# Eight of the thirteen score blocks of a cross-attention batch as three fp32r products, with the copies and waits this needs, in a fused Flamingo layer on one core

## The chip, the cores and the metric

The kernel runs on one core of a Trainium2 chip. The metric is the device time of one execution in microseconds (us); lower is better. A core has TensorE (PE, the matrix engine), VectorE (DVE), ScalarE (ACT), GpSimd (POOL) and SyncE (SP, which here only issues transfers). Each engine runs its own instructions strictly in order, and they wait for each other at semaphores. In the tables PEld is the loading of the stationary operand, which overlaps the matmuls.

## What is computed

One layer with two halves. The first is attention from 256 queries over 1601 context rows, for each of 16 batches; the second a mixture of eight experts (top 1) and a shared expert. The change touches the first half alone.

```python
def _L0_xattn_ref(k, v, q, Wk, Wv, bv, Wq, bq, Wo, bo):      # k = v = ctx_1024, q = layernorm(x)
    kp = jnp.einsum('bsd,ed->bse', k, Wk)
    vp = jnp.einsum('bsd,ed->bse', v, Wv) + bv
    qp = jnp.einsum('bsd,ed->bse', q, Wq) + bq
    scores = jnp.einsum('bqd,bkd->bqk', qp, kp) * scale
    probs = jax.nn.softmax(scores, axis=-1)
    ctx = jnp.einsum('bqk,bkd->bqd', probs, vp)
    return jnp.einsum('bqd,ed->bqe', ctx, Wo) + bo
...
x = x + jnp.tanh(g_xattn[0]) * _L0_xattn_ref(ctx_1024, ctx_1024, _layernorm(x), ...)
x = x + jnp.tanh(g_ffn[0]) * _L0_ffn_ref(_layernorm(x), ...)
```

All is float32: x is 16 x 256 x 128, the context 16 x 1601 x 128.

## The kernel before

Wq and Wk are folded into one matrix, Wv and Wo into another, so that raw context is used for scores and for weighting. The 16 batches go through a software pipeline of 16 steps; `step(b)` stands once for each engine and does in one pass: the scores of batch b, the softmax and weighting of batch b-1, the output projection of b-2, the second normalization and routing logits of b-3, the placing and scattering of rows of b-4, and ahead of it the query of b+1 and the input statistics of b+3. Steps 0 to 4 and 13 to 15 are written out, steps 5 to 12 are a loop of two. Behind the steps stand the last weighting, the shared expert and 39 expert tiles, which the change leaves alone. In what follows "step" is one pass, and "step n" the one that makes the scores of batch n.

PE, in its order: score blocks 0 to 12 (`scores` L1134, `scores_last` L1148), each a 128 x 256 product of a context chunk in `ctx_raw` and the query in `q_t`, with pieces of other batches between them (`turn_xn2` L1215, `places` L1202, `logits` L1222, `turn_o` L1186 behind block 6, `turn_x` L1128, `project` L1192 behind block 8, `query` L1133 behind block 9); then `weigh` (L1178), 26 products of 128 x 129, into which `turn_max` (L1160) and `spread` (L1165) are set behind products 8 and 17. Scores stand in PSUM (`ps_s`, six banks of two blocks); bank k is free for the next batch when DVE's `less` k has read it.

DVE: `less_last` (L792) and six `less` (L796) subtract the row maximum, `invert_sums` (L804), then the running maximum of the new scores (`more_tops` L766, `fold_tops` L770, `last_tops` L778 and L781) with `find_top` (L835, L838), `pick_place` (L858), `find_place` (L861, L865, which gives `row_new`) and `result` (L809) between; then `negated_max` (L786), `choose` (L843, L845, L847, L851: the one-hot choice of an expert) and `statistics` of batch b+3 (L751, L757).

ACT: the exponentials (L573), `keep_tops` (L578), `keep_xn2` (L608, L609), `divide_o` (L596: the output of batch b-2 divided by its sums into `o_n`), `keep_o` (L602), `keep_xn_t` (L545), `keep_query` (L550), `normalize` (L556), `spread_diagonal` (L584: the maximum on a diagonal, for `spread`), `keep_less_max` (L590), and in steps 4 to 12 `split_high` (L621: the fp32r part of an expert's weights).

POOL: `scale_rows` (L464 to L472), `keep_xn2_lo` (L442), `scatter` (L482: two transfers of rows whose descriptors POOL makes, which wait for `row_new`), `add_bias` (L456), `reciprocal_std2` (L423 to L430), `reciprocal_std` (L411 to L418), `split_low` (L450).

SP: `load_context` (L287) waits until the scores of batch b-2 are done and issues the transposed context of batch b into `ctx_raw` (L291), then waits for the weighting of b-2 and issues the context rows of b (L274, L275); the loop then issues an expert's weights.

The one matmul that the change replaces in part:

```python
                last = pe.matmul(ps_s[:, c * T * 128:(c + 1) * T * 128], ctx_raw[par][:, c * 128:(c + 1) * 128], q_t[par][:, :],
                                 start=True, stop=True)
```

## Time and profile before

| what | value |
|---|---|
| median of 3 runs | 344.16 us (343.97 to 344.19) |
| the profiled execution | 344.66 us |
| its span in the trace | 342.9 us |
| PE busy | 331.4 us, 97% |
| DVE busy | 255.4 us, 74% |
| ACT busy | 198.2 us, 58% |
| POOL busy | 172.4 us, 50% |
| TensorE clock granted | 0.998 of full speed |

The busy shares are means over parts of the program with different limits: steps 0 to 15 take the first 227 us or so, the experts the rest. The steps can be followed in the chain of work that ended last: where it is all PE, PE sets the time. The profiled execution is 0.50 us above the median, and 1.76 us of it lie outside the span.

### The profile page before, as it was taken

The page shows a single profiled execution, that of the slowest core. Times are in us where ns is not written, and L with a number is a line of the kernel's source. Part 1 is how long each engine was busy: PE and PEld are TensorE (multiplying, and loading weights), DVE is VectorE, ACT ScalarE, POOL GpSimd, SP SyncE. Part 2 cuts the span into 40 slices and gives each one's busy share as a digit, 9 for nine tenths or more (in the row PEclk, how much of TensorE's full clock was granted, in tenths as well). Part 3 has the DMA queues.
Part 4 walks back from the last instruction along what each step waited for, and adds up shares of the span by engine and source line. Part 5 has one row for each costly group of instructions (what it writes and reads, how often), then busy time and mean ns, then how long its engine had stood idle before and what let it go on. Part 6 is the DMA issues. An engine that isn't in the chain of part 4 may idle for free.

```text
span 342.9 us, 8815 instructions
## 1 busy us (share of the span) xinstructions
PE 331.4 (97%) x2328; PEld 296.5 (86%) x2329; DVE 255.4 (74%) x774; ACT 198.2 (58%) x512; POOL 172.4 (50%) x310
## 2 busy tenths in 40 slices
PE   7989999999999999999999999999998999999995
PEld 6779899898998999989989999888786888888884
DVE  2686877978889888888798877974685666676456
ACT  3355765866859658677586674666322554555420
POOL 6332042375665755756557435335740566666742
PEclk9999999999999999999999999999999999999999
DMA  6990624617347165172461642300541233322167
GB/s 210 300 302 8 193 54 139 203 53 239 109 132 230 42 203 164 74 237 79 158 209 41 196 125 85 106 8 17 154 79 46 79 88 86 88 81 77 55 230 268
DMA packets 45611, 44.97 MB, mean 131 GB/s; under 512 B 3088, under 2 KB 40096, under 8 KB 45584
## 3 DMA queue, kind: packets, MB, share of 16 engines
q1 hardware_dynamic: 42736, 39.70, 37.6%
q0 software_dynamic: 2272, 4.67, 4.2%
q10 hardware_dynamic: 576, 0.26, 0.4%
q8 instruction: 13, 0.21, 0.3%
q14 instruction: 14, 0.11, 0.1%
HBM read 36.87 MB, written 7.76 MB: 130 GB/s over the span
## 4 chain that ended last, share of the span: by engine, by line
PE 85%; DVE 5%; issue 3%; POOL 2%; DMA 2%; ACT 1%; DVEq 0%; SPq 0%; POOLq 0%; ACTq 0%
PE ps_o L1178 25%; PE ps_s L1142 23%; PE ps_s L1430 5%; PE ps_s L1400 3%; PE ps_s L1401 3%; PE ps_s L1402 3%; PE ps_s L1415 3%; PE ps_q L1133 2%; PE ps_o L1192 2%; PE ps_q L1222 2%; PE ps_q L1155 2%; DMA sorted_x<-xs,row_new 2%; PE ps_s L1246 2%; DVE probs_t_all L796 2%; PE ps_o L1186 1%
## 5 line engine op out<-in xcount | busy, mean ns | idle before, releaser
L1178 PE MATMUL ps_o<-ctx_rows_all,probs_t_all 128*128 128x129 f32 (+1 forms) x832 | 100.3, 274 | 0.0
L1178 PEld LDWEIGHTS ps_o<-ctx_rows_all,probs_t_all 128*128 128x128 f32 (+1 forms) x832 | 98.1, 191 | 1.7
L1142 PE MATMUL ps_s<-q_t,ctx_raw 128*128 128x256 f32 x384 | 95.2, 380 | 0.7 <-DVE probs_t_all L796 0.4
L1142 PEld LDWEIGHTS ps_s<-q_t,ctx_raw 128*128 128x128 f32 x384 | 68.3, 190 | 7.9 <-issue 1.0
L573 ACT ACTIVATE probs_t_all<-probs_t_all 128x512 f32<-128x512 f32 x96 | 59.2, 623 | 2.6 <-DVE probs_t_all L796 2.5
L796 DVE TENSOR_TENSOR probs_t_all<-ps_s,less_max 128x512 f32<-128x512 f32 x96 | 58.7, 677 | 0.0
L530 POOL DMA_INDIRECT token_y<-y_sorted,numbers x39 | 37.7, 967 | 34.6 <-DVE y_sorted L1078 18.2
L482 POOL DMA_INDIRECT sorted_x<-xs,row_new x32 | 32.8, 1025 | 40.5 <-DVE row_new L865 34.7
L766 DVE TENSOR_TENSOR tops<-ps_s,tops 128x512 f32<-128x512 f32 x64 | 43.9, 686 | 3.9 <-PE ps_s L1142 1.6
L584 ACT ACTIVATE spread_max<-ident,neg_max 128x128 fp32r<-128x128 f32 x32 | 11.1, 394 | 35.0 <-DVE neg_max L786 35.0
L728 ACT ACTIVATE ctx_raw<-ps_s 128x256 f32<-128x256 f32 x39 | 14.9, 383 | 28.3 <-PE ps_s L1402 28.3
L1072 DVE TENSOR_TENSOR ctx_raw<-ps_s,ctx_raw 128x256 f32<-128x256 f32 x39 | 16.5, 424 | 14.0 <-ACT ctx_raw L728 13.8
L1430 PE MATMUL ps_s<-ctx_rows_all,ctx_raw 128*128 x156 | 24.1, 277 | 0.0
L456 POOL TENSOR_TENSOR X<-X,b_vo 128x256 f32<-128x256 f32 (+1 forms) x16 | 11.7, 735 | 20.9 <-ACT xn L556 19.2
L1430 PEld LDWEIGHTS ps_s<-ctx_rows_all,ctx_raw 128*128 128x128 f32 x156 | 20.5, 191 | 0.3
L442 POOL TENSOR_TENSOR xn_lo<-xn_new,xn_hi 128x256 fp32r<-128x256 f32 (+1 forms) x16 | 12.0, 747 | 16.1 <-ACT xn_hi L609 14.7
L679 ACT ACTIVATE silu_wide<-ps_s 128x512 f32<-128x512 f32 x16 | 9.5, 598 | 18.3 <-PE ps_s L1230 15.8
L1400 PE MATMUL ps_s<-w_gu_hi,x_hi 128*128 x39 | 18.9, 484 | 0.6 <-DVE ctx_raw L1072 0.6
L778 DVE TENSOR_TENSOR tops_q<-ps_s,tops_q 128x256 f32<-128x256 f32 x32 | 13.6, 424 | 3.2 <-PE ps_s L1142 0.7
L1415 PEld LDWEIGHTS ps_s<-ident,ctx_raw 128*128 128x128 f32 x78 | 10.6, 140 | 6.1 <-issue 0.7
L1401 PE MATMUL ps_s<-w_gu_lo,x_hi 128*128 x39 | 15.4, 396 | 0.0
L556 ACT ACTIVATE xn<-X,shift,rstd 128x128 f32<-128x128 f32 (+1 forms) x32 | 13.9, 482 | 2.7 <-POOL shift L418 2.7
(170 smaller groups left out, 650.9 us busy)
## 6 DMA issues: line engine op xcount, KB each, us to landing
ctx_raw<-ctx_t SPq DMA_DIRECT2D x16, 800.5 KB, 6.0
ctx_rows_all<-ctx_n SPq DMA_DIRECT2D x16, 768.0 KB
x_sorted<-sorted_x SPq DMA_DIRECT2D x39, 64.5 KB
w_raw<-expert_gu SPq DMA_DIRECT2D x8, 256.0 KB, 4.4
probs_t_all<-token_y SPq DMA_DIRECT2D x4, 512.0 KB, 5.4
out<-X SPq DMA_DIRECT2D x7, 256.0 KB, 2.8
X<-x SPq DMA_DIRECT2D x1, 1536.0 KB, 10.5
token_y<-y_sorted,numbers POOLq DMA_INDIRECT x39, 2.2
```

The lines of the kernel that those rows point to most:

```text
L482: pool.indirect_dma_start(sorted_x[:, :], bass.IndirectOffsetOnAxis(row_new[par][:, t:t + 1], 0), xs[par][:, t, :], None).then_inc(scatter ...
L530: pool.indirect_dma_start(token_y[:, :], bass.IndirectOffsetOnAxis(numbers[:, j:j + 1], 0), y_sorted[j % DEPTH][:, :], None).then_inc(y_ou ...
L573: act.activation(probs_t[par][:, 2 * k:2 * k + 2, :, :], probs_t[par][:, 2 * k:2 * k + 2, :, :], ACT.Exp).then_inc(S["exp_done"], 1)
L766: dve.tensor_tensor(tops[:, :], ps_s[:, k * BANK:(k + 1) * BANK], tops[:, :], ALU.max).then_inc(S["max_step"], 1)
L796: dve.tensor_tensor(probs_t[par][:, 2 * k:2 * k + 2, :, :].rearrange("p c t q -> p c (t q)"), ps_s[:, k * BANK:(k + 1) * BANK].rearrange(" ...
L1072: dve.tensor_tensor(hid[j][:, :], ps_gu[j][:, FF:2 * FF], silu[j][:, :], ALU.mult).then_inc(S["hid_ready"], 1)
L1142: last = pe.matmul(ps_s[:, c * T * 128:(c + 1) * T * 128], ctx_raw[par][:, c * 128:(c + 1) * 128], q_t[par][:, :], start=True, stop=True)
L1178: last = pe.matmul(ps_o[:, t * A:(t + 1) * A], probs_t[par][0:n, c, t, :], ctx_rows[par][0:n, c, :], start=(c == 0), stop=(c == KC - 1))
L1400: pe.matmul(ps_gu[j], x_hi[j][:, :], w_gu_hi[:, cols], start=True, stop=False)
L1401: pe.matmul(ps_gu[j], x_hi[j][:, :], w_gu_lo[:, cols], start=False, stop=False)
L1415: last = pe.transpose(ps_ht[1 - j][:, c * 128:(c + 1) * 128], hid[1 - j][:, c * 128:(c + 1) * 128], ident[:, :])
L1430: last = pe.matmul(ps_y[j][:, 0:D], hid_t[j][:, c, :], w_down[:, bass.ds((e * FC + c) * D, D)], start=(c == 0), stop=(c == FC - 1))
```

## The change

- Blocks 0 to 7 of batches 3 to 15 are no longer one float32 matmul of `ctx_raw` and `q_t` but three fp32r matmuls that add up in PSUM: high context by high query, high context by low query, low context by high query. Blocks 8 to 12 stay as they were.
- The high parts are copies on ACT to fp32r: the context of batch b+1 in two halves of 128 x 512 (`split_context_high`, one ahead of exponential 2, one behind `keep_o`), and the query (`keep_query_hi`, 128 x 256). `divide_o` stays ahead of the first half. Exponentials 3, 4 and 5 move behind `keep_xn_t` and `keep_query_hi`.
- The low parts are differences: of the context on POOL (`split_context_low`, two of 128 x 512, one ahead of and one behind `scatter`), of the query on DVE (`keep_query_lo`, 128 x 256, between `choose` and `statistics`).
- PE: `turn_max` stands behind 6 weighting products, `spread` behind 13, and a wait for the low query and the first half of the low context stands 4 products from the end; the other half is waited for at block 4.
- SP issues the rows of batch b-1 behind the transposed context of batch b, which is so no longer held up by the wait for the weighting.

```diff
+    SPLIT = 8
+    PIECE = SPLIT // 2
+    FROM = 3
...
+        ctx_hi = sb("ctx_hi", [128, SPLIT * 128], F32R)
+        ctx_lo = sb("ctx_lo", [128, SPLIT * 128], F32R)
+        q_hi = sb("q_hi", [128, T * 128], F32R)
+        q_lo = sb("q_lo", [128, T * 128], F32R)
...
+        def in_parts(b):
+            return type(b) is not int or FROM <= b < B
...
                 sp.dma_start(ctx_raw[par][:, 0:NK], ctx_t[b]).then_inc(ctx_t_in[par], 16)
+                if type(b) is not int or b > 2:
+                    load_rows_next(b - 1, 1 - par)
+            def load_rows_next(b, par):
                 wait(sp, "pv_done", b - 1)
                 settle(sp)
...
                 load_context(b, b % 2)
+            load_rows_next(B - 1, 1)
             sp.wait_ge(S["pv_done"], B)
...
+            def split_context_low(b, par, h):
+                cols = slice(h * PIECE * 128, (h + 1) * PIECE * 128)
+                wait(pool, "ctx_hi_ready", 2 * (b - FROM) + h + 1)
+                settle(pool)
+                pool.tensor_tensor(ctx_lo[:, cols], ctx_raw[par][:, cols], ctx_hi[:, cols].bitcast(F32),
+                                   ALU.subtract).then_inc(S["ctx_lo_ready"], 1)
...
                     keep_xn2_lo(b - 3)
+                if in_parts(b + 1):
+                    split_context_low(b + 1, 1 - par, 0)
                 if has(-4):
                     scatter(b - 4, par)
+                if in_parts(b + 1):
+                    split_context_low(b + 1, 1 - par, 1)
                 if type(b) is int and b == 1:
...
+            def keep_query_hi(b, par):
+                wait(act, "q_ready", b + 1)
+                wait(act, "scores_done", PARTS * (b - 1) + SPLIT // 2)
+                act.activation(q_hi[:, :], q_t[par][:, :], ACT.Copy).then_inc(S["q_hi_ready"], 1)
+            def split_context_high(b, half, par, h):
+                cols = slice(h * PIECE * 128, (h + 1) * PIECE * 128)
+                wait(act, ctx_t_in[par], 16 * half + 16)
+                wait(act, "scores_done", PARTS * (b - 1) + (h + 1) * PIECE // 2)
+                settle(act)
+                act.activation(ctx_hi[:, cols], ctx_raw[par][:, cols], ACT.Copy).then_inc(S["ctx_hi_ready"], 1)
...
                 if has(-2):
                     divide_o(b - 2)
+                if in_parts(b + 1):
+                    split_context_high(b + 1, half + par, 1 - par, 0)
                 if has(-1):
                     exponential(b - 1, 1 - par, 2)
                 if has(-2):
                     keep_o(b - 2)
-                if has(-1):
-                    exponential(b - 1, 1 - par, 3)
+                if in_parts(b + 1):
+                    split_context_high(b + 1, half + par, 1 - par, 1)
                 if has(1):
                     keep_xn_t(b + 1)
                 if has(-1):
-                    exponential(b - 1, 1 - par, 4)
+                    exponential(b - 1, 1 - par, 3)
                 if has(-3):
                     exp_top(b - 3, 1 - par)
                 if has(1):
                     keep_query(b + 1, 1 - par)
+                if in_parts(b + 1):
+                    keep_query_hi(b + 1, 1 - par)
                 if has(-1):
+                    exponential(b - 1, 1 - par, 4)
                     exponential(b - 1, 1 - par, 5)
                 if has(2) and not starting(b):
                     normalize(b + 2, par)
...
+            def keep_query_lo(b, par):
+                wait(dve, "q_ready", b + 1)
+                wait(dve, "q_hi_ready", b - FROM + 1)
+                wait(dve, "scores_done", PARTS * (b - 1) + SPLIT // 2)
+                settle(dve)
+                dve.tensor_tensor(q_lo[:, :], q_t[par][:, :], q_hi[:, :].bitcast(F32), ALU.subtract).then_inc(S["q_lo_ready"], 1)
...
+                if in_parts(b + 1):
+                    keep_query_lo(b + 1, 1 - par)
                 if has(3):
                     statistics(b + 3, 1 - par)
...
-                if c == 0:
+                if c == (SPLIT if in_parts(b) else 0):
                     wait(pe, ctx_t_in[par], 16 * half + 16)
                     wait(pe, "q_ready", b + 1)
                 if c % 2 == 0:
                     wait(pe, "less_done", PARTS * (b - 1) + c // 2 + 2)
-                last = pe.matmul(ps_s[:, c * T * 128:(c + 1) * T * 128], ctx_raw[par][:, c * 128:(c + 1) * 128], q_t[par][:, :],
-                                 start=True, stop=True)
+                block = ps_s[:, c * T * 128:(c + 1) * T * 128]
+                cols = slice(c * 128, (c + 1) * 128)
+                if c < SPLIT and in_parts(b):
+                    if c == PIECE:
+                        wait(pe, "ctx_lo_ready", 2 * (b - FROM) + 2)
+                    pe.matmul(block, ctx_hi[:, cols], q_hi[:, :], start=True, stop=False)
+                    pe.matmul(block, ctx_hi[:, cols], q_lo[:, :], start=False, stop=False)
+                    last = pe.matmul(block, ctx_lo[:, cols], q_hi[:, :], start=False, stop=True)
+                else:
+                    last = pe.matmul(block, ctx_raw[par][:, cols], q_t[par][:, :], start=True, stop=True)
                 if c % 2 == 1:
                     last.then_inc(S["scores_done"], 1)
...
-                    weigh(b - 1, earlier, 1 - par, 0, range(0, 8))
+                    weigh(b - 1, earlier, 1 - par, 0, range(0, 6))
                 if has(0):
                     turn_max(b)
                 if starting(b):
                     idle(ps_o, 2 * FILL)
                 if has(-1):
-                    weigh(b - 1, earlier, 1 - par, 0, range(8, KC))
-                    weigh(b - 1, earlier, 1 - par, 1, range(0, 4))
+                    weigh(b - 1, earlier, 1 - par, 0, range(6, KC))
                 if has(0):
                     spread(b)
                 if starting(b):
                     idle(ps_o, 3 * FILL)
                 if has(-1):
-                    weigh(b - 1, earlier, 1 - par, 1, range(4, KC))
+                    weigh(b - 1, earlier, 1 - par, 1, range(0, 9))
+                if in_parts(b + 1):
+                    wait(pe, "q_lo_ready", b - FROM + 2)
+                    wait(pe, "ctx_lo_ready", 2 * (b - FROM) + 3)
+                if has(-1):
+                    weigh(b - 1, earlier, 1 - par, 1, range(9, KC))
             pe.wait_ge(S["ld_w"], 16)
             pe.wait_ge(S["bias_cols"], 1)
```

PE's order inside the loop of steps 5 to 12, from the last score block to the end of the weighting: first the kernel before (L1155 is the last score block, L1160 `turn_max`, L1165 `spread`, L1178 the weighting), then the changed kernel (the same are L1216, L1221, L1226, L1239).

```order
114 L1155 MATMUL ps_q<-q_t,ctx_raw 65x256
115 L212 ISA
116 L1178 MATMUL ps_o<-ctx_rows_all,probs_t_all 128x129 x8
117 L212 ISA
118 L1160 MATMUL ps_q<-ident,tops_q 128x128 x2
119 L1178 MATMUL ps_o<-ctx_rows_all,probs_t_all 128x129 x9
120 L1165 MATMUL ps_q<-spread_max,ones_r 128x256
121 L1178 MATMUL ps_o<-ctx_rows_all,probs_t_all 128x129 x9
```

```order
177 L1216 MATMUL ps_q<-q_t,ctx_raw 65x256
178 L219 ISA
179 L1239 MATMUL ps_o<-ctx_rows_all,probs_t_all 128x129 x6
180 L219 ISA
181 L1221 MATMUL ps_q<-ident,tops_q 128x128 x2
182 L1239 MATMUL ps_o<-ctx_rows_all,probs_t_all 128x129 x7
183 L1226 MATMUL ps_q<-spread_max,ones_r 128x256
184 L1239 MATMUL ps_o<-ctx_rows_all,probs_t_all 128x129 x9
185 L219 REGISTER_ALU
186 L1239 MATMUL ps_o<-ctx_rows_all,probs_t_all 128x129 x4
```

`turn_max` moved two products forward, `spread` four, and the weighting now ends with a wait and four products.

POOL's order at the start of a step in the same loop, before (L442 is `keep_xn2_lo`, L482 `scatter`, L456 `add_bias`) and after (L458, L505, L479; L465 are the two halves of the low context).

```order
86 L442 TENSOR_TENSOR xn_lo<-xn_new,xn_hi 128x256
87 L212 REGISTER_ALU
88 L482 DMA sorted_x<-xs,row_new 34688x129 x2
89 L212 REGISTER_ALU
90 L456 ISA
91 L456 TENSOR_TENSOR X<-X,b_vo 128x256
92 L423 TENSOR_SCALAR mv<-mv 128x2
```

```order
90 L458 TENSOR_TENSOR xn_lo<-xn_new,xn_hi 128x256
91 L219 ISA
92 L465 TENSOR_TENSOR ctx_lo<-ctx_raw,ctx_hi 128x512
93 L219 REGISTER_ALU
94 L505 DMA sorted_x<-xs,row_new 34688x129 x2
95 L219 REGISTER_ALU
96 L465 TENSOR_TENSOR ctx_lo<-ctx_raw,ctx_hi 128x512
97 L219 REGISTER_ALU
98 L479 ISA
99 L479 TENSOR_TENSOR X<-X,b_vo 128x256
100 L439 TENSOR_SCALAR mv<-mv 128x2
```

One half of the low context now stands ahead of the two transfers, the other between them and `add_bias`.

DVE's order there after the maximum, in the changed kernel (L830 is `negated_max`, L894 to L902 `choose`, L838 the new difference, L795 `statistics`); before, the rows were the same without L838.

```order
185 L830 TENSOR_REDUCE neg_max<-ps_q 128x2
186 L876 BN_AGGR mv<-stats 128x2 x2
187 L219 REGISTER_ALU
188 L894 TENSOR_TENSOR tie<-tie,rank_f 128x16
189 L219 REGISTER_ALU
190 L896 TENSOR_REDUCE first<-tie 128x2
191 L219 REGISTER_ALU
192 L898 TENSOR_TENSOR onehot<-tie,first 128x16
193 L902 TENSOR_TENSOR seen<-seen,onehot 128x8
194 L838 TENSOR_TENSOR q_lo<-q_t,q_hi 128x256
195 L795 ISA
```

The difference for the query stands behind the expert's choice and ahead of the statistics.

## Rows read from the trace of the kernel before

**Rows 1.** Table of stretches, one per step (3 and 7); its columns stand first.
```profile
core 0: us, PE busy (x) PEld busy (x) DVE busy (x) ACT busy (x) POOL busy (x), PEclk, DMA share, GB/s
47.94:61.64 13.70, 13.70 (x99) 12.71 (x98) 11.37 (x34) 9.27 (x24) 4.13 (x11) 1.00 0.40 121
103.21:117.06 13.85, 13.85 (x101) 12.68 (x101) 11.84 (x37) 9.95 (x25) 8.38 (x16) 1.00 0.45 147
```

**Rows 2.** Chain that ended last: start us, length us, engine, output, line, count.
```profile
101.08 0.12 PE ps_q L1165
...
103.21 1.73 PE ps_s L1142 x8
...
106.96 0.27 PE ps_o L1186 x2
...
331.68 0.23 PE ps_s L1228
```

**Rows 3.** DVE in order of time, step 7: start, length, operation [idle before].
```profile
101.74 0.42 DVE L792 TENSOR_TENSOR probs_t_all<-ps_q,less_max 65x256 f32<-65x256 f32 x1 [0.41 <-ACT less_max L590]
...
108.47 0.16 DVE L865 TENSOR_REDUCE row_new<-place 128x2 uint32<-128x16 f32 x1
108.91 0.42 DVE L809 TENSOR_TENSOR X<-ps_o,X 128x256 f32 x1 [0.28 <-PE ps_o L1192]
...
111.53 0.42 DVE L781 TENSOR_TENSOR tops_q<-ps_q,tops_q 65x256 f32<-65x256 f32 x1
...
112.96 0.42 DVE L786 TENSOR_REDUCE neg_max<-ps_q 128x2 f32<-128x256 f32 x1 [0.61 <-PE ps_q L1160]
...
113.46 0.14 DVE L843 TENSOR_TENSOR tie<-tie,rank_f 128x16 f32<-128x16 f32 x1
...
113.84 0.17 DVE L847 TENSOR_TENSOR onehot<-tie,first 128x16 bf16<-128x16 f32 x1
...
115.50 0.42 DVE L792 TENSOR_TENSOR probs_t_all<-ps_q,less_max 65x256 f32<-65x256 f32 x1 [0.19 <-ACT less_max L590]
```

**Rows 4.** PE, `turn_max` of step 7 in order of time.
```profile
112.54 0.38 PE L1160 MATMUL ps_q<-ident,tops_q 128*128 128x128 f32 x2
```

**Rows 5.** POOL in order of time, steps 6 and 7.
```profile
100.37 0.72 POOL L426 TENSOR_TENSOR rstd<-mv,powers 128x2 f32<-128x2 f32 x1
...
103.22 1.28 POOL L450 TENSOR_TENSOR w_gu_lo<-w_raw,w_gu_hi 128x512 f32 x1
...
109.54 1.08 POOL L482 DMA_INDIRECT sorted_x<-xs,row_new  x1 [2.67 <-DVE row_new L865]
...
111.90 0.74 POOL L456 TENSOR_TENSOR X<-X,b_vo 128x256 f32 x1
```

**Rows 6.** DVE and POOL where small DVE operations took long: POOL, DVE, at two places.
```profile
11.60 1.44 POOL L456 TENSOR_TENSOR X<-X,b_vo 128x256 f32<-128x256 f32 x2 [1.50 <-DVE b_vo L920]
...
11.79 0.64 DVE L928 TENSOR_TENSOR up_to<-rank_f 128x64 f32<-128x64 f32 x1
...
237.99 0.61 POOL L472 TENSOR_TENSOR xs<-xn,score 128x256 f32<-128x256 f32 x1
...
238.16 0.47 DVE L847 TENSOR_TENSOR onehot<-tie,first 128x16 bf16<-128x16 f32 x1
```

**Rows 7.** ACT in order of time, step 7.
```profile
105.86 0.62 ACT L596 ACTIVATE o_n<-ps_o,den_inv 128x128 f32<-128x128 f32 x2
...
115.47 0.63 ACT L621 ACTIVATE w_gu_hi<-w_raw 128x512 f32 x1
```

**Rows 8.** SP's issues in order of time, and the landing time of transposed context.
```profile
106.05 0.33 SPq L291 DMA_DIRECT2D ctx_raw<-ctx_t  x1
...
DMA to landing us min/median/max: 5.5/6.0/10.4
```

**Rows 9.** DVE, the same wait at the end of step 13, where `statistics` is absent.
```profile
198.64 0.42 DVE L792 TENSOR_TENSOR probs_t_all<-ps_q,less_max 65x256 f32<-65x256 f32 x1 [1.27 <-ACT less_max L590]
```

More of the change, by code:

```diff
@@ L185, in flamingo_layer @@
                  "scores_done tops_kept max_step max_turned neg_max_ready diag_ready spread_done less_max_ready less_done exp_done "
-                 "stats_part stats_ready veps_ready rstd_ready shift_part shift_ready xn_ready xt_done xt_ready "
+                 "stats_part stats_ready veps_ready rstd_ready shift_part shift_ready xn_ready xt_done xt_ready ctx_hi_ready ctx_lo_ready q_hi_ready q_lo_ready "
                  "query_done q_ready pv_done o_ready o_turned o_t_ready proj_done "
```

## The prediction

> **What bounds the kernel now.** I read the table of stretches first [rows 1], then the chain of work that ended last [rows 2], then the three other engines in order of time over one step [rows 3 to 9]. In the table PE is busy for the whole of every step: 13.85 of 13.85 us in step 7, which stands for steps 4 to 14; step 3 takes 13.70. The chain says the same, matmul after matmul. DVE has 11.84 us of work in that step, ACT 9.95, POOL 8.38. But DVE's work is a loop with little air: in step 7 it waits 0.28 us for `project`, 0.61 for `turn_max` and 0.19 or 0.41 for the maximum [rows 3]. So what PE saves is a gain only as far as the other loops let it, and I work out each loop by itself. L is the start of `less_last` on DVE, 101.74 and then 115.50 in the rows.
>
> **PE.** A float32 block of 256 columns takes 0.432 us (1.73 for eight instructions, two to a block) [rows 2]. One fp32r matmul of 256 columns, `spread`, adds 0.12 to the chain; one of 512 columns adds 0.23 [rows 2], of which half is 0.117. A block of three is therefore 0.35 to 0.36; were the extra of the 512-column one (0.02 over 512 columns at 2.4 GHz) a fixed cost, 0.127 each and 0.38. I take 0.353, as `spread` has the very width: 0.08 saved per block, 0.64 in a step, 13.22 us for PE alone (13.45 with 0.38). 104 blocks would give 8.3 us in all, if nothing else held.
>
> **Transfers.** The context of the next batch is now needed by ACT some 3 us into a step. Before, it was issued at 106.05, 2.8 us into step 7, and takes 6.0 us to land (10.4 at most) [rows 8]. By the new order it is issued once the scores before are done, some 9 us earlier. It costs nothing; left where it was, it would have cost about 6 us a step. The rows still wait for the weighting and are needed a step later.
>
> **ACT** gets two copies of 128 x 512 at 0.63 [rows 7] and one of 128 x 256 at some 0.4: 1.65, so 11.6 of 13.4 us. The copies stand where ACT used to wait for PE or ran ahead of it, and exponentials 3 to 5 have until the weighting reaches them. What tells is the path through `divide_o`: its end stands 4.74 behind L (105.86 + 0.62 - 101.74) [rows 3, 7]. PE takes it up in some 0.15 (estimate, two hand-overs such as those in rows 3), the transposes take 0.42 until the next engine starts, as `turn_max` (112.54 to 112.96) [rows 3, 4]. From the end of `turn_o` (107.23) to the start of `negated_max` PE's order took 5.73; block 7 is 0.08 shorter and two weighting products (0.45) now stand behind `turn_max`: 5.20. From `negated_max` to the next L 2.35 without the wait (115.50 - 112.96 - 0.19), and 0.45 for the query's low part. Sum 13.31, and 0.1 for the context copy that now stands ahead of `keep_o`: 13.4 us. So even without a new collision a step falls by 0.45, not by 0.64.
>
> **DVE** gets one operation of 128 x 256, 0.42 as L786 [rows 3] and 0.03 between. Its loop: L to the end of L781 is 10.21, less the 0.28 of waiting that vanishes 9.93; 0.15 and 0.42 for `turn_max`, then 2.35 and 0.45: 13.30. `turn_max` two products earlier is needed for that, else PE would add to it.
>
> **POOL, and what decides.** POOL gets 2 x 1.28 us as L450 [rows 5], 10.9 of 13.9 in sum. The first half fits into its wait for `row_new` (2.67 us idle at 109.54). The second stands behind the transfers, and here it meets DVE. Two rows show what happens when a DVE operation with both inputs in SBUF meets a POOL operation that reads SBUF: L847, 0.17 in rows 3, took 0.47 at 238.16 and ended 0.03 behind POOL's L472; L928, of 64 columns, took 0.64 at 11.79 and ended 0.11 behind the first of two L456 (11.60 to 12.32) [rows 3, 6]. Before, `choose` (113.46 to 114.2) came when POOL had nothing to do, `add_bias` having ended at 112.64 [rows 3, 5]. Now: the first transfer starts at L + 7.80, `add_bias` used to start at L + 10.16 (111.90); there now starts the second half, until L + 11.44, then `add_bias` until L + 12.18. `choose` begins at L + 9.93 + 0.15 + 0.42 + 0.50 = L + 11.0, inside the half; its third operation, 0.4 later, falls inside `add_bias`. So L847 ends at about L + 12.25, and what used to follow it until the next L without the wait is 1.30 (115.50 - 0.19 - 114.01), with the query's difference 1.75: L + 14.0. This loop goes through both engines, since the transfers wait for `row_new`, and is longer than all the others, and than the 13.86 of before.
>
> The Trainium skill says so outright ("SBUF — State Buffer", "Who interferes with whom"): a DVE instruction with two SBUF inputs contends with a GpSimd instruction that reads SBUF, and the one that comes second waits until the first is over. By that rule the trace agrees (0.47 for 0.17); were there no such lock, the sum would be that of the first rival below.
>
> **The sum,** against the profiled execution (344.66, which is 0.50 over the median). Steps 4 to 12 have `scatter`, second half, `add_bias`, `choose` and `statistics` together: 9 x (14.0 - 13.86) = +1.3. Step 3 has no scatter, so its halves are early: 13.5 for 13.70, -0.2. In steps 13 and 14 `statistics` is absent and DVE has 1.27 us to spare [rows 9], so PE and ACT set the pace: about 13.5, -0.35 each. Step 15 copies nothing for a next batch: -0.45. Sum -0.05. Everything behind the steps is as it was. Forecast: 344.6 for the execution, **344.1 us** as the median. What two executions of this kernel can be told apart by is about 0.2%, 0.7 us; I use it as the bound for "same".
>
> **Rivals.**
> - *No blocking worth the name*: DVE's small operations slip in between, or POOL's second half is done before. Then a step takes 13.4: 9 x -0.46 - 1.35 = -5.5, 338.7 us. If only one of the two collisions happens, about 13.65: -3.2, 341. For it: both rows of blocking are of one event each, the operations read only 16 columns, and the two engines' phases are known to 0.2 us only. Against: L + 11.0 stands 0.4 from either end of the busy stretch.
> - *Slower*: the query's difference starts at about L + 12.5, behind L851. POOL, which is now late, begins `reciprocal_std2` at L + 12.2 and its power (L426, 0.72 us, two SBUF inputs) [rows 5] at L + 12.65. If the difference comes behind that, it waits 0.7 more: 14.7 a step, 9 x 0.85 - 1.35 = +6.3, **350.4 us**. It decides from a shift of DVE by only 0.15 us, for instance if `choose` starts behind the second half and waits out all of `add_bias` (then 14.35 by itself, 347).
> - *The change does not do what it says*: fp32r matmuls in a row cost 0.127 or more. With 0.127 PE alone is at 13.45, under the loop of 14.0, and nothing of the sum changes in steps 4 to 12. Only at over 0.16 each would PE be the bound again; the row of 0.23 for 512 columns speaks against it.
>
> **How the numbers follow.** Chances: the forecast's loop 0.43, within about 1.5 us of 344.1; less or no blocking 0.33 (338.7 to 342); the power or a whole `add_bias` in the way 0.24 (347 to 350.4). The range of 8 in 10 reaches well into both: 339.5 to 349.0. The forecast's own range is 342.8 to 345.8, which is 0.06 faster, 0.22 same, 0.15 slower by the 0.2% bound. Together: faster 0.39, same 0.22, slower 0.39.
>
> **What would show each step right or wrong.** Step by step in the changed kernel: the chain should give about 1.41 us for the first twelve fp32r matmuls of a step (1.53 if 0.127 each). Steps 5 to 12 should take 14.0 us, with PE no longer busy throughout: some 0.5 us idle ahead of block 0 (released by `less`) and of `turn_o` (released by `o_n`). The DVE rows of `choose` should be long, about 0.5 for its first and 0.5 for its third operation, in steps 4 to 12 and short in step 3; POOL's second half should start where the second transfer ends. If `choose` keeps 0.14 and 0.17, the first rival holds; if the query's difference takes over 0.8, the second. Steps 13 to 15 should be shorter than before in any case. The prediction fails as a whole if POOL is so late that the second transfer starts later, or if ACT's copies hold up `turn_o` and `project` by more than the 0.1 I gave.

## The result and the profile after

| | before | after |
|---|---|---|
| median | 343.98 us (343.42 to 344.87) | 344.70 us (344.00 to 346.41) |
| ratio, 95% interval | | 1.0023 (1.0014 to 1.0031) |
| profiled execution, its span | 344.66, 342.9 us | 344.19, 342.0 us |
| PE, DVE, ACT, POOL busy | 331.4, 255.4, 198.2, 172.4 us | 329.3, 266.1, 215.4, 205.6 us |

The change costs 0.7 us, a quarter of a per cent. Single executions of either kernel differ by a microsecond or two, and the two profiled ones lie on the wrong sides of their medians. So I compare steps, which in before repeat to 0.01 us from one to the next, and take totals from the medians.

A table of stretches (columns as in rows 1) of steps 3 and 7, from the start of block 0 to that of the next:

```profile
47.10:60.35 13.25, 13.25 (x108) 12.61 (x107) 11.35 (x34) 10.07 (x26) 6.46 (x11) 1.00 0.50 155
102.38:116.41 14.03, 13.95 (x109) 12.73 (x109) 12.67 (x37) 11.12 (x28) 10.54 (x18) 1.00 0.47 145
```

Step 3 fell by 0.45 against [rows 1], of the 0.64 that PE has less to do. Step 7 rose by 0.18. The chain of work that ended last (columns as in rows 2), start of step 7:

```profile
100.82 0.28 issue
101.30 0.27 DVE probs_t_all L843
101.64 0.69 DVE probs_t_all L847
102.38 0.39 PE ps_s L1200
102.76 0.12 PE ps_s L1201
102.88 0.12 PE ps_s L1202
103.00 0.12 PE ps_s L1200
```

The fp32r products cost what was forecast, 0.12 each where they follow each other. But the chain now enters PE from DVE's `less` (L847), and ahead of that stands "issue", time in which DVE waited for nothing that the profile shows. DVE in order of time over the same step, with the columns of rows 3:

```profile
100.64 0.25 DVE L801 BATCH_NORM_AGGREGATE mv<-stats 128x2 f32<-128x6 f32 x2 [0.17 <-DVE stats L795]
101.30 0.42 DVE L843 TENSOR_TENSOR probs_t_all<-ps_q,less_max 65x256 f32<-65x256 f32 x1 [0.42 <-issue]
...
107.98 0.15 DVE L916 TENSOR_REDUCE row_new<-place 128x2 uint32<-128x16 f32 x1
...
112.05 0.42 DVE L830 TENSOR_REDUCE neg_max<-ps_q 128x2 f32<-128x256 f32 x1 [0.17 <-PE ps_q L1221]
112.39 0.24 DVE L876 BATCH_NORM_AGGREGATE mv<-stats 128x2 f32<-128x6 f32 x2
112.55 0.89 DVE L894 TENSOR_TENSOR tie<-tie,rank_f 128x16 f32<-128x16 f32 x1
113.47 0.17 DVE L896 TENSOR_REDUCE first<-tie 128x2 f32<-128x16 f32 x1
113.67 0.17 DVE L898 TENSOR_TENSOR onehot<-tie,first 128x16 bf16<-128x16 f32 x1
...
114.19 0.42 DVE L838 TENSOR_TENSOR q_lo<-q_t,q_hi 128x256 fp32r<-128x256 f32 x1
...
115.37 0.39 DVE L843 TENSOR_TENSOR probs_t_all<-ps_q,less_max 65x256 f32<-65x256 f32 x1
```

POOL in the same view:

```profile
106.75 1.29 POOL L465 TENSOR_TENSOR ctx_lo<-ctx_raw,ctx_hi 128x512 fp32r<-128x512 f32 x1 [0.43 <-ACT ctx_hi L589]
109.06 1.08 POOL L505 DMA_INDIRECT sorted_x<-xs,row_new  x1 [1.03 <-DVE row_new L916]
110.45 0.95 POOL L505 DMA_INDIRECT sorted_x<-xs,row_new  x1 [0.31 <-issue]
111.43 1.29 POOL L465 TENSOR_TENSOR ctx_lo<-ctx_raw,ctx_hi 128x512 fp32r<-128x512 f32 x1
112.69 0.71 POOL L479 TENSOR_TENSOR X<-X,b_vo 128x256 f32 x1
```

`choose` meets POOL, as forecast, and not quite as forecast. Its first operation (L894, 0.14 in [rows 3]) begins inside the second half of the low context. It ends 0.04 behind `add_bias` (L479), and its third (L898) then finds POOL done. So it is held over the last 0.17 of the one POOL operation and the whole of the next; since it takes 0.14 by itself, the rows can't tell whether it waited for the second half at all or only for `add_bias`, which the second half has made late. Steps 6 to 12 all look like this (0.88 to 0.89). The collision closes the predicted loop. It does not show as one wait of PE: 0.25 us at block 0, the rest in small pieces before the last score block (7.48 us from block 0 to there; 6.86 in the kernel with the gain alone, told of below). The forecast wait ahead of `turn_o` is not among the waits that the profile lists.

The context is issued early, as the text on transfers had it (SP in order of time, as rows 8), and nothing in the steps waits for it:

```profile
96.24 0.33 SPq L302 DMA_DIRECT2D ctx_raw<-ctx_t  x1
```

Step by step on PE, from the start of the last score block of one step to that of the next (us; each is a difference of two starts in the trace). The profiled executions of before and after, and of two experiments told of below:

| interval | before | after | after, steps written out | four blocks, written out |
|---|---|---|---|---|
| 1 to 2 | 13.52 | 13.08 | 13.07 | 13.08 |
| 2 to 3, 3 to 4 | 13.69, 13.86 | 13.25, 13.64 | 13.25, 13.66 | 13.40, 13.69 |
| 4 to 5, 5 to 6 | 13.86, 13.85 | 14.09, 13.80 | 13.61, 13.87 | 13.56, 13.57 |
| 6 to 7, 8 to 9, 10 to 11 | 13.85 to 13.86 | 14.47, 14.47, 14.44 | 13.86, 14.12, 13.86 | 13.56 to 13.57 |
| 7 to 8, 9 to 10, 11 to 12, 12 to 13 | 13.85 to 13.86 | 14.01, 13.97, 14.00, 14.01 | 13.89, 13.88, 13.96, 13.77 | 13.56 to 13.60 |
| 13 to 14, 14 to 15 | 13.85, 13.20 | 13.27, 12.62 | 13.27, 12.62 | 13.56, 12.91 |

In after the sums are -0.44 (1 to 2), -0.66 (2 to 4), +2.56 (nine intervals, 4 to 13) and -1.16 (13 to 15): +0.30. The part behind the last block of step 15 took 122.39 us in the one execution and 121.35 in the other; among the kernels below it lies anywhere from 121.3 to 123.6, so I read nothing into it.

### The profile page after: what moved, and what is told of

It reads as the page before. It is cut to its first block, busy times and chain, and to the rows that moved or that the text cites. A ratio compares the mean times of both kernels' runs of the same rounds, so it can differ in the third digit from the quotient of the medians.

```text
span 342.0 us, 9250 instructions
## 1 busy us (share of the span) xinstructions
PE 329.3 (96%) x2432; PEld 295.8 (86%) x2433; DVE 266.1 (78%) x787; ACT 215.4 (63%) x551; POOL 205.6 (60%) x336
## 4 chain that ended last, share of the span: by engine, by line
PE 75%; DVE 12%; issue 6%; POOL 2%; ACT 2%; DVEq 1%; DMA 1%; ACTq 0%; POOLq 0%
PE ps_o L1239 18%; PE ps_s L1204 11%; PE ps_s L1495 5%; DVE probs_t_all L847 4%; PE ps_s L1465 3%; PE ps_s L1200 3%; PE ps_s L1307 3%; PE ps_s L1202 3%; PE ps_s L1201 3%; PE ps_s L1467 3%; PE ps_s L1466 3%; PE ps_s L1480 2%; PE ps_q L1186 2%; PE ps_o L1253 2%; PE ps_q L1216 2%
## 5 line engine op out<-in xcount | busy, mean ns | idle before, releaser
L1239 PE MATMUL ps_o<-ctx_rows_all,probs_t_all 128*128 128x129 f32 (+1 forms) x832 | 100.3, 274 | 0.0
L1239 PEld LDWEIGHTS ps_o<-ctx_rows_all,probs_t_all 128*128 128x128 f32 (+1 forms) x832 | 98.1, 191 | 1.6
L612 ACT ACTIVATE probs_t_all<-probs_t_all 128x512 f32<-128x512 f32 x96 | 57.9, 623 | 2.9 <-DVE probs_t_all L847 2.9
L847 DVE TENSOR_TENSOR probs_t_all<-ps_s,less_max 128x512 f32<-128x512 f32 x96 | 58.7, 676 | 0.0
L1204 PE MATMUL ps_s<-q_t,ctx_raw 128*128 128x256 f32 x176 | 46.0, 380 | 0.7 <-DVE probs_t_all L847 0.4
L505 POOL DMA_INDIRECT sorted_x<-xs,row_new x32 | 32.8, 1025 | 21.8 <-DVE row_new L916 15.6
L465 POOL TENSOR_TENSOR ctx_lo<-ctx_raw,ctx_hi 128x512 fp32r<-128x512 f32 x26 | 33.3, 1283 | 8.3 <-ACT ctx_hi L589 7.6
L1204 PEld LDWEIGHTS ps_s<-q_t,ctx_raw 128*128 128x128 f32 x176 | 30.9, 190 | 3.8 <-issue 1.0
L1200 PE MATMUL ps_s<-q_hi,ctx_hi 128*128 128x256 f32 x104 | 32.8, 316 | 0.7 <-DVE probs_t_all L847 0.7
L1201 PE MATMUL ps_s<-q_lo,ctx_hi 128*128 128x256 f32 x104 | 29.3, 282 | 0.0
L1202 PE MATMUL ps_s<-q_hi,ctx_lo 128*128 128x256 f32 x104 | 29.3, 281 | 0.0
L1200 PEld LDWEIGHTS ps_s<-q_hi,ctx_hi 128*128 128x128 f32 x104 | 19.7, 189 | 1.5 <-DVE probs_t_all L847 1.3
L458 POOL TENSOR_TENSOR xn_lo<-xn_new,xn_hi 128x256 fp32r<-128x256 f32 (+1 forms) x16 | 12.0, 749 | 13.6 <-ACT xn_hi L648 13.1
L1201 PEld LDWEIGHTS ps_s<-q_lo,ctx_hi 128*128 128x128 f32 x104 | 19.8, 190 | 0.0
```

The source lines that it names most:

```text
L465: pool.tensor_tensor(ctx_lo[:, cols], ctx_raw[par][:, cols], ctx_hi[:, cols].bitcast(F32), ALU.subtract).then_inc(S["ctx_lo_ready"], 1)
L505: pool.indirect_dma_start(sorted_x[:, :], bass.IndirectOffsetOnAxis(row_new[par][:, t:t + 1], 0), xs[par][:, t, :], None).then_inc(scatter ...
L612: act.activation(probs_t[par][:, 2 * k:2 * k + 2, :, :], probs_t[par][:, 2 * k:2 * k + 2, :, :], ACT.Exp).then_inc(S["exp_done"], 1)
L847: dve.tensor_tensor(probs_t[par][:, 2 * k:2 * k + 2, :, :].rearrange("p c t q -> p c (t q)"), ps_s[:, k * BANK:(k + 1) * BANK].rearrange(" ...
L1200: pe.matmul(block, ctx_hi[:, cols], q_hi[:, :], start=True, stop=False)
L1201: pe.matmul(block, ctx_hi[:, cols], q_lo[:, :], start=False, stop=False)
```

## Experiments

Three steps in the loop of two are long, 14.4 instead of 14.0; they are those behind the loop's jump back (four passes of two steps, so three jumps). The theory of the first four runs: POOL's second half, behind the transfers, holds `choose` and closes the loop of 14.0. Rivals: the reordering itself costs; or the new copies are harmless and the fp32r blocks bring less than they should.

### The second half behind `reciprocal_std`

```diff
-                if in_parts(b + 1):
-                    split_context_low(b + 1, 1 - par, 1)
...
                 reciprocal_std(...)
+                if in_parts(b + 1):
+                    split_context_low(b + 1, 1 - par, 1)
                 if splits(b):
                     split_low(...)
```

> The changed kernel with the second half of the low context moved on POOL from between the row transfers and `add_bias` to behind `reciprocal_std`, still ahead of the expert's weight split. Nothing is left out. Theory (DVE's `choose` is held up by POOL's second half and `add_bias` in a row, 0.88 us for its first operation in steps 6 to 12): that operation is back at 0.14 to 0.2, the steps 4 to 12 fall from a mean of 14.2 to 13.5 or 13.8 (the higher where DVE's loop jumps back), and the kernel takes 339 to 341 us. Rival (the loop through `divide_o` and the waits on PE sets the steps, the blocking is hidden by it): steps stay over 14.0, time within 1 us of 344.7.

342.75 us, ratio 0.9947 (0.9930 to 0.9963): the direction is right, the size half. DVE and POOL in order of time, step 7:

```profile
107.60 0.68 DVE L912 TENSOR_TENSOR seen<-seen,onehot 128x8 bf16<-128x8 bf16 x1
108.20 0.16 DVE L916 TENSOR_REDUCE row_new<-place 128x2 uint32<-128x16 f32 x1
...
112.25 0.43 DVE L894 TENSOR_TENSOR tie<-tie,rank_f 128x16 f32<-128x16 f32 x1
```

```profile
106.97 1.29 POOL L465 TENSOR_TENSOR ctx_lo<-ctx_raw,ctx_hi 128x512 fp32r<-128x512 f32 x1
109.28 1.08 POOL L505 DMA_INDIRECT sorted_x<-xs,row_new  x1 [1.03 <-DVE row_new L916]
...
111.92 0.72 POOL L479 TENSOR_TENSOR X<-X,b_vo 128x256 f32 x1 [0.30 <-ACT xn L595]
```

Two collisions stand where one was. `choose` still meets `add_bias` (0.43, not 0.89; in the steps without a jump ahead of them 0.27), where it had been expected free. And POOL, with 1.29 us more ahead of it, does the first half so late that DVE's `seen` (L912, 0.16 in after) waits it out, which delays `row_new` and the transfers; in those other steps `seen` takes even 1.2. Steps took 13.55, and 14.27 to 14.31 at the jump.

### The second half as a fill

Instead of the difference POOL writes zeros, of about the same duration, at the same place. The low parts of blocks 4 to 7 are left out of the computation by this.

```diff
                 if in_parts(b + 1):
-                    split_context_low(b + 1, 1 - par, 1)
+                    fill_context_low(b + 1)        # memset of 128 x 1440
```

> The changed kernel with the second half of the low context replaced on POOL by one memset of 1440 columns, about as long (1.28 us estimated from 1.70 for 1920 columns). It leaves out the low part of the context for blocks 4 to 7 (it is zero). Theory (what blocks is that POOL reads SBUF while DVE's operation has two SBUF inputs): with POOL just as busy, but only writing, the first operation of `choose` is not held up by it; `add_bias` behind it may still hold up one of the four by up to 0.4. Time 340 to 343 us. Rival (any busy POOL holds DVE up, or only the order counts): the first operation still takes 0.7 to 0.9, time 344 to 345.

345.17 us, 1.0017 (1.0007 to 1.0027), as long as after, and `tie` takes 0.90 to 0.92 in steps 6 to 13: the rival held. But time and steps do not tell what holds `choose`, for here too it starts some 0.1 us before `add_bias`, which reads SBUF, and ends 0.05 behind that. What tells is step 4, where DVE comes earlier (DVE, then POOL, in order of time):

```profile
70.75 0.40 DVE L900 TENSOR_TENSOR tie<-tie,rank_f 128x16 f32<-128x16 f32 x1
```

```profile
69.76 1.31 POOL L472 MEMSET ctx_lo<- 128x1440 f32 x1
71.02 0.73 POOL L485 TENSOR_TENSOR X<-X,b_vo 128x256 f32<-128x256 f32 x1
```

A DVE operation with both inputs in SBUF, 0.14 by itself, would have been done before `add_bias` started; it ended 0.08 behind the end of the fill, just as it ended 0.08 behind the difference in step 4 of after. So the collision does not need POOL to read, by this one event; no other in the trace separates the two. The Trainium skill ("SBUF — State Buffer", "Who interferes with whom") says that such an operation contends with a GpSimd instruction that reads SBUF, "not with one that only writes it". This measurement, a single event, speaks against the second half of the sentence, and decides here.

### Only the order, and only the costs

Two kernels take the change apart. One is the new order of PE, ACT and SP with no split and all blocks in float32; the other makes all copies and waits as after does, but computes all blocks in float32:

```diff
-                if c < SPLIT and in_parts(b):
+                if False:
...
-                if c == (SPLIT if in_parts(b) else 0):
+                if c == 0:
```

> The kernel before with the change's orders alone: `turn_max` behind 6 and `spread` behind 13 weighting products, exponentials 3 to 5 moved back on ACT, the transposed context issued early by SP; all blocks float32, no copies, no differences. Theory: PE sets the steps as before, 13.86 each; only steps 0 to 2, where DVE waits over 1 us for the maximum, are shorter, by 1.5 us in all: 342.5 us. Rival (the early transposed context or the later exponentials cost something): 344 or more.

> The changed kernel with all copies, differences, orders and waits, but all score blocks as float32 matmuls of the raw operands; the split operands are made and not used. Theory (in steps 4 to 12 the loop through DVE, the row transfers, POOL's second half and `add_bias` sets the pace, whatever PE takes up to 14.0): steps 5 to 12 stay near 14.0 to 14.2, steps 13 to 15 and 3 go back to the 13.86 of PE alone, so the time is only 1.5 to 3.5 us over the changed kernel (346 to 348), though PE has 8.3 us more work. Rival (PE's part counts in full, the collision adds on top): 8 us more, 352 to 353.

The order alone: 344.27 us, 0.9995 (0.9986 to 1.0005). I had expected a gain of 1.5; there is none. Steps 3 to 14 keep 13.86, PE's own work; the maximum that comes earlier brings `less_last` forward, once (in step 1 it starts 4.29 behind the start of the last score block, in before 5.19), and after that there is nothing to collect, since PE is the bound. Of what it gained in interval 1 to 2 (0.45) the last interval gave back 0.31 (13.51 for 13.20).

The costs alone: 346.54 us, 1.0076 (1.0058 to 1.0094), as expected. So the three products for a block are worth 1.0076 - 1.0023, or 1.8 us, of the 8.3 that PE has less to do, and the traces show them in the intervals 2 to 4 (0.77) and 13 to 15 (1.16). Its intervals from 6 to 13 are those of after to 0.06 us (14.48 and 14.00): there PE's 0.64 us saved bring nothing at all, the loop through DVE and POOL sets the time with either kind of product.

### Only the gain

The splits are made once, for batch 3, and every later batch uses those: what is left out is the splitting of batches 4 to 15.

```diff
-                if in_parts(b + 1):
+                if type(b) is int and b + 1 == FROM:
                     split_context_low(b + 1, 1 - par, 0)
... (likewise the other half, both high halves, both parts of the query)
```

> The changed kernel with copies and differences made for batch 3 alone and used again for all later batches; PE does the same fp32r products. It leaves out the splitting of batches 4 to 15, so their scores are not theirs. Theory: nothing collides, and PE sets the pace with 13.22 us a step, less what the path through `divide_o` takes back: 13.2 to 13.5. Time 336 to 339 us. Rival (three fp32r matmuls in a row do not run at 0.12 once fed, or another loop holds at 13.9): 342 or more.

337.05 us, 0.9802 (0.9784 to 0.9821), as expected: 7.6 us below after. From interval 6 to 7 to interval 11 to 12, steps take 13.36 (13.33 to 13.37), near PE's 13.22, and the operations of `choose` are back at 0.14 and 0.17. The copies and their collisions together eat the whole gain and 0.8 us more; this run takes away both and so does not part them.

### Fewer blocks

With four blocks there is one low piece of 128 x 512, ahead of the transfers, and nothing behind them. With six blocks the piece is 128 x 768.

```diff
-    SPLIT = 8
-    PIECE = SPLIT // 2
+    SPLIT = 4        # 6 in the other
+    PIECE = SPLIT
...
-                if in_parts(b + 1):
-                    split_context_low(b + 1, 1 - par, 1)
```

> The changed kernel with 4 instead of 8 blocks in three parts: the first half's copy and difference stay, the second half's copy on ACT and difference on POOL are gone. Nothing is left out. Theory: PE saves 0.32 us a step instead of 0.64 and nothing collides, `choose` is short; a step takes 13.5 to 13.6, and the kernel 339.5 to 341.5 us, so less on PE gives more. Rival (the DVE difference or the first half costs as much): 343 to 345.

> The changed kernel with six blocks in three parts, in one piece of 128 x 768: one copy on ACT, one difference on POOL ahead of the row transfers, none behind them. Nothing is left out. Theory: PE alone 13.38 us a step, DVE's loop 13.3, no long operation in `choose`; steps of 13.4 to 13.5 and 13.8 to 13.9 at the loop's jumps, 340.5 to 341.5 us, less than with four blocks (341.9). Rival (POOL's piece of about 1.9 us ends too late and meets `find_place` on DVE or delays the transfers): as much as or more than with four blocks.

Four blocks: 341.92 us, 0.9933 (0.9914 to 0.9953), 0.4 us over the expected range. Half the work saved on PE, and a gain where eight blocks lose. Steps are 13.56, which is PE's own work (13.86 less four times 0.08 is 13.54), and 13.95 at the jumps. `choose` had been expected short, but it is blocked, by `add_bias` alone (step 7, DVE and then POOL in order of time):

```profile
111.73 0.43 DVE L890 TENSOR_TENSOR tie<-tie,rank_f 128x16 f32<-128x16 f32 x1
```

```profile
111.40 0.72 POOL L479 TENSOR_TENSOR X<-X,b_vo 128x256 f32 x1 [0.78 <-ACT xn L593]
```

Six blocks: 342.56 us, 0.9958 (0.9944 to 0.9971), 13.62 and 14.03; it had been expected below four blocks, and its rival held. The longer piece reaches into `seen`, as it did above; DVE and then POOL:

```profile
107.83 0.91 DVE L908 TENSOR_TENSOR seen<-seen,onehot 128x8 bf16<-128x8 bf16 x1
108.67 0.15 DVE L912 TENSOR_REDUCE row_new<-place 128x2 uint32<-128x16 f32 x1
```

```profile
106.90 1.83 POOL L465 TENSOR_TENSOR ctx_lo<-ctx_raw,ctx_hi 128x768 fp32r<-128x768 f32 x1 [0.64 <-ACT ctx_hi L587]
109.76 1.08 POOL L505 DMA_INDIRECT sorted_x<-xs,row_new  x1 [1.03 <-DVE row_new L912]
```

### Without the loop

What of the long steps at the jump? Steps 5 to 12 are written out on PE, ACT, DVE and POOL at once, first in the kernel after, then in the kernel before as a control, and in three of the variants.

```diff
-            for b in range(5):
-                alone(b)
-            with eng.Fori(2, 2 + E // 2) as i:
-                step(2 * i + 1, i, 1, lambda k: True)
-                step(2 * i + 2, i + 1, 0, lambda k: True)
-            for b in range(5 + E, B):
+            for b in range(B):
                 alone(b)
```

> The changed kernel with steps 5 to 12 written out on PE, ACT, DVE and POOL instead of a loop of two steps. Nothing is left out. Theory (in the changed kernel DVE's loop is critical, and the 0.42 us in which it waits for nothing before `less_last` at the loop's jump back now counts, where before it lay in the wait for the maximum): the steps of 14.44 to 14.47 us that stand at the three jumps fall to 14.0 to 14.1, the time falls by 1.0 to 1.4 us, to about 343.5. Rival (the long and short steps alternate for another reason, such as the buffers' parity, or code loading for longer code costs as much): no fall, 344.7 or more.

> The kernel before with steps 5 to 12 written out on PE, ACT, DVE and POOL instead of looped; nothing else is changed. Theory: in the kernel before, the jump back on DVE (0.41 us ahead of less_last) lies inside the wait for the maximum that ACT turns, so writing the steps out brings nothing: 344.0 us, ratio 0.998 to 1.002, steps 4 to 14 all at 13.86. Rival: writing the steps out is worth some 1.9 us to any kernel of this build (instruction supply on several engines, not DVE's jump in a loop that DVE bounds): ratio 0.9945.

| | ratio (95%) | median us | steps 5 to 12, us |
|---|---|---|---|
| after, written out | 0.9968 (0.9952 to 0.9983) | 343.07 | 13.77 to 13.96, once 14.12 |
| before, written out | 1.0033 (1.0011 to 1.0055) | 345.17 | 13.85 to 13.86 |

After falls by 0.55% (1.9 us, where 1.0 to 1.4 was expected) and becomes faster than before. The control rules out that writing steps out is good in itself: in before all steps stay the same to 0.01 us, the first by 0.15 longer, and the median is 1 us higher, with a wide spread (344.09 to 346.87), of which I found no single cause. So the loop cost after 1.9 us by the ratios; by the steps of the traces, from the last block of step 2 to that of step 15, 180.04 - 177.62 = 2.4. DVE's waits between 61 and 200 us, summed by line (us in total, times, longest), in after:

```profile
DVE X L860 <- PE ps_o L1253: 2.6, 9, 0.3
DVE neg_max L830 <- PE ps_q L1221: 1.7, 10, 0.2
DVE mv L801 <- DVE stats L795: 1.6, 9, 0.2
DVE probs_t_all L843 <- issue: 1.2, 3, 0.4
```

and in before, written out:

```profile
DVE neg_max L781 <- PE ps_q L1155: 6.0, 10, 0.6
DVE probs_t_all L787 <- ACT less_max L585: 5.0, 10, 1.3
```

In before DVE waits at `less_last` for ACT in every step. Looped, its idle time there is 0.41 behind the jump and 0.19 otherwise [rows 3]; `less_last` starts 0.51 behind the start of `less_max` in the one (101.23 to 101.74) and 0.41 in the other (115.09 to 115.50). ACT in before, in order of time:

```profile
101.23 0.38 ACT L590 ACTIVATE less_max<-ps_q 128x256 f32<-128x256 f32 x1 [0.97 <-PE ps_q L1165]
...
115.09 0.38 ACT L590 ACTIVATE less_max<-ps_q 128x256 f32<-128x256 f32 x1 [0.97 <-PE ps_q L1165]
```

So the jump, some 0.4 us, just fits: it outlasts the wait by 0.1, and PE, which bounds, does not notice. In after `less_max` is there before DVE is, the wait is gone, and the jump shows as "issue": 3 x 0.4, as it does in the other looped kernels measured here (0.38 to 0.42 each). That is about half of the 2.4. The rest, 0.19 us in the other steps too (from one `less_last` to the next 14.06 against 13.87), is in small gaps: `onehot` to the next `less_last` 1.53 against 1.44, `row_new` to the first transfer 0.93 against 0.85; in the loop the waits have to be worked out in registers first, which I take for the cause but did not test apart. Nor did I take out the loop on DVE alone; that the jump which counts is DVE's is read from these rows.

> Four fp32r blocks, one low piece, and steps 5 to 12 written out. Theory: with four blocks looped, steps took 13.56 and three of them, those with the jump back, 13.95; written out all take 13.56: 3 x 0.39 = 1.2 us less than four blocks looped (ratio 0.9933), so 0.990, 340.6 us. PE alone then stands at 13.54 and bounds again. Rival: the jump's 0.39 is replaced by other waits, ratio 0.993.

> Eight fp32r blocks, the second low half behind reciprocal_std on POOL, and steps 5 to 12 written out. Theory: the looped form had 13.55 and, at three jumps, 14.27 to 14.31; written out all take about 13.55: 3 x 0.73 = 2.2 us less than its ratio of 0.9947, so 0.9883, 340.2 us. Rival: only DVE's own jump (0.42 each) goes and the rest of the 0.73 belongs to POOL being late in any case (first half against DVE's seen and row_new): 1.2 less, ratio 0.991, 341.2 us.

> Six fp32r blocks, one low piece of 128 x 768, and steps 5 to 12 written out. Theory: looped steps took 13.62 and 14.03 at three jumps; written out 13.62 throughout: 1.2 less than its ratio of 0.9958, so 0.992, 341.4 us, no better than four blocks since DVE's seen waits out the low piece (0.9 us instead of 0.16). Rival: without the jumps POOL keeps ahead of DVE, the piece ends before seen, and PE alone sets the pace, 13.4 us a step: ratio 0.985, 339 us.

| | ratio (95%) | median us | steps 5 to 12, us |
|---|---|---|---|
| four blocks | 0.9882 (0.9854 to 0.9910) | 340.23 | 13.56 to 13.60 |
| second half late | 0.9939 (0.9915 to 0.9963) | 342.23 | 13.61 to 13.78 |
| six blocks | 0.9928 (0.9902 to 0.9954) | 341.77 | 13.66 to 13.71 |

All three lost the long steps. **Four blocks, written out, is the best of all**: 1.2% below before (340.23 us where before took 344.08 on the same chip). Its steps are PE's own work, so only less work for PE could shorten them. Six blocks gave what was expected, and `seen` still waits out the piece (0.97 us), although `choose` is free (0.14). The late second half missed its 0.9883 by far: its steps fell by 1.9 us in the trace, as wanted, but the part behind step 15 was 1.8 us longer in the profiled execution (123.5 against 121.8), and its runs spread from 339.93 to 343.70. Why that part differs is open.

## Why the prediction was off, point by point

The forecast was 344.1 us and no measurable change; it came to 344.70, ratio 1.0023, a slowdown just beyond the 0.2% that I had set as the bound. The range (339.5 to 349.0) holds it. The loop held likeliest is the one that closed, with terms that were mis-sized, and some of the agreement is luck.

- **PE**: right. 0.12 for each fp32r product, 0.35 for a block.
- **Transfers**: right. Issued at 96.24, 6.1 us ahead of block 0 of step 7, where it was 2.8 behind: 9 us earlier, and not waited for.
- **ACT**: right in being no bound.
- **POOL and DVE**: right in place, lucky in the period. The second half, `add_bias` and `choose` collide; `tie` ends at L + 12.14 and `onehot` at L + 12.54 (forecast L + 12.25), and the next L comes 1.53 later (1.75 forecast): 14.07 for a forecast of 14.0. Two errors offset here. The first operation, not the first and the third, takes the whole wait, which makes `onehot` 0.29 later; the text had held that for the slower rival (14.35). And the way from there to L is 0.22 shorter: the query's difference adds 0.35 from its start to that of the next operation, not 0.45, and the rest takes 1.18, not 1.30. In step 4 DVE comes 0.25 us before `add_bias` starts and gets in ahead of it, and both operations are long, 0.38 and 0.41, as forecast for all steps; two rows of DVE and one of POOL:

```profile
70.19 0.38 DVE L894 TENSOR_TENSOR tie<-tie,rank_f 128x16 f32<-128x16 f32 x1
...
70.80 0.41 DVE L898 TENSOR_TENSOR onehot<-tie,first 128x16 bf16<-128x16 f32 x1
```

```profile
70.44 0.73 POOL L479 TENSOR_TENSOR X<-X,b_vo 128x256 f32<-128x256 f32 x1
```

- **The step that failed is the term 9 x (14.0 - 13.86) = +1.3.** It measured +2.56, 0.28 a step for 0.14. I wrote down one period for all nine steps, from rows in which DVE waits for `less_max`, and did not ask what else lay inside that wait. The rows had it: the same wait is 0.41 behind the jump and 0.19 otherwise [rows 3]. The working ran from an L behind the jump (101.74) to the next, which has no jump ahead of it (115.50), subtracted the 0.19 there and so never met the 0.41. The 0.41 does not vanish: the jump of the loop needs it by itself, and once DVE bounds, it comes on top. The three steps behind it are 0.34 longer than the others from one `less_last` to the next (14.40 for 14.06), 1.0 us of the missing 1.3; on PE the three long intervals together stand 1.38 over 14.0, and the other six 0.12 under it. Taking out the loop brought the steps to 13.87, and in the kernel before it changed none.
- **Step 3**: -0.2 forecast, -0.66 measured for the intervals 2 to 4. It is the products' gain: with float32 blocks in the new order these intervals keep 13.69 and 13.86. **Interval 1 to 2**, -0.44, was not in the sum at all: the new order of `turn_max` acts from the first weighting on. By the run of the order alone this is no lasting gain in a kernel that PE bounds.
- **Steps 13 to 15**: -1.15 forecast for three steps, -1.16 measured in the last two intervals alone, -0.58 in each where -0.35 had been set for steps 13 and 14. That the sums agree is luck.
- The rest, 0.4 us between the steps' +0.30 and the medians' +0.7, lies outside what one trace can tell.
- **Rivals**: for no blocking (338.7) there is no measured price, since no run keeps all copies and is free of collisions; the kernel with the gain alone, 337.05, leaves out the copies too. The power ahead of `q_lo` (350.4) did come first, and held nothing: `q_lo` took 0.42 to 0.43 in steps 3 to 14, in step 7 wholly inside the power (DVE above, 114.19 to 114.61), though the power has two SBUF inputs. The forecast had no row of a power meeting such an operation. POOL in order of time:

```profile
113.97 0.72 POOL L442 TENSOR_TENSOR rstd<-mv,powers 128x2 f32<-128x2 f32 x1
```

- The rival that fp32r does not pay was wrong as a cause, yet near the truth in effect: with DVE and POOL in a loop of 14 us, the saving bought 1.8 of 8.3 us.

## What to carry to other kernels

When a step's time is shared by several loops, take off the bound only as much as the next loop gives: here half the blocks gave a gain of 0.7% (1.2% without the loop) where all of them gave a loss, since each further block needs work on an engine that collides. Before a wait is counted as vanishing, ask what it covers: compare its length at the loop's jump with its length elsewhere; where it is longer, the jump may be what it hides, and comes back as bare time. And move an operation on POOL only after looking at which small DVE operations with two SBUF inputs fall into its new place, in this step and, through the transfers, in the next.

## What was new of the hardware

- A POOL operation that only writes SBUF held a DVE operation with two SBUF inputs as one that reads does: 0.40 us for 0.14, ending 0.08 behind the fill (one event).
- Not every POOL operation that reads SBUF holds such a DVE operation: inside the power of 128 x 2 (0.72 us, two SBUF inputs) the query's difference kept its 0.42.
- With two POOL operations in a row it depends on tenths of a microsecond which of them a DVE operation gets ahead of. Begun 0.17 us or less before the end of the first, `tie` ended behind the second (0.88 to 0.89 for 0.14, steps 6 to 12); begun 0.21 and 0.30 before it (steps 13 and 4), it ended behind the first (0.32 and 0.38).
- The jump back of this loop costs DVE some 0.4 us in which it starts nothing (three times 0.38 to 0.42); it is free as long as DVE waits there for something else (no step of before changed when it went).
